# Graph attention edge stages: GpSimd's two rests per group of gathers become waits for TensorE's scores

## The edit

The two rests go, with their semaphore and their tile. From group 4 on, GpSimd waits before the gather of tile 3 until TensorE has made the scores of the preceding group (`s["scores"]` starts at 2, so g + 2 stands for group g - 1), and before the gather of tile 10 until TensorE has turned the finished scores of the preceding group.

```diff
@@ edges @@
-        pause = tmp("pause", [P, 4])
...
-        names = ("idx", "rest", "rows0", "rows1", "rows2", "pieces", "eattr0", "eattr1", "rel0", "rel1", "hotT", "part",
+        names = ("idx", "rows0", "rows1", "rows2", "pieces", "eattr0", "eattr1", "rel0", "rel1", "hotT", "part",
...
-            cst = v["cst"]
             pool.sem_inc(s_on, 1)
...
                     pool.wait_ge(s["msg"], 16 * g + k + 1)
+                    if g > 3 and k == 3:
+                        pool.wait_ge(s["scores"], g + 2)
+                    if g > 3 and k == 10:
+                        pool.wait_ge(s["turned"], g)
                     nc.gpsimd.indirect_dma_start(
                         out=rows[:, (16 * g + k) % RT, :], out_offset=None, in_=table[0:NP],
                         in_offset=bass.IndirectOffsetOnAxis(ap=idx[:, g % 3, k:k + 1], axis=0)).then_inc(s[f"rows{g % 3}"], 16)
-                    if k in (2, 9):
-                        rests = 2 * g + (k == 9)
-                        if rests > 0:
-                            pool.wait_ge(s["rest"], rests)
-                        nc.gpsimd.tensor_tensor(pause[:], row_iota[:, 1:5], cst[:, 1:2].broadcast_to((P, 4)), ALU.pow
-                                                ).then_inc(s["rest"], 1)
```

## The program it belongs to

```python
def gat_conv(x, src, dst, edge_attr, W, att_src, att_dst, W_e, att_e, bias, n_nodes):
    Hh, C = att_src.shape                      # 8 heads, 32 features each
    xp = (x @ W).reshape(-1, Hh, C)
    a_src = jnp.einsum('nhc,hc->nh', xp, att_src)
    a_dst = jnp.einsum('nhc,hc->nh', xp, att_dst)
    w_e = jnp.einsum('dhc,hc->dh', W_e.reshape(-1, Hh, C), att_e)
    alpha = jax.nn.leaky_relu(a_src[src] + a_dst[dst] + edge_attr @ w_e, NEG_SLOPE)
    m = jax.lax.stop_gradient(jax.ops.segment_max(alpha, dst, num_segments=n_nodes))
    ex = jnp.exp(alpha - m[dst])
    denom = jax.ops.segment_sum(ex, dst, num_segments=n_nodes)
    alpha = ex / (denom[dst] + 1e-16)
    msg = xp[src] * alpha[:, :, None]
    out = jax.ops.segment_sum(msg, dst, num_segments=n_nodes)
    return out.reshape(n_nodes, Hh * C) + bias
```

## Baseline

| | |
|---|---|
| time, median of 3 runs | 3483.14 us (3473.07 to 3484.37) |
| profiled execution: its own time, and its span | 3490.14 us, 3488.3 us |
| PE busy / DVE busy / ACT busy / POOL busy | 2531.1 / 2145.2 / 1133.7 / 2269.3 us |
| edge stages | about 120 to 1450 us and 1570 to 2865 us of the span |
| gathers (L710) | 1662, 1610.9 us busy, 969 ns each |
| rests (L717) | 208, 218.4 us busy, 1050 ns each |
| DMA queues | gathers 288.39 MB (queue of kind software_dynamic); two queues of kind instruction, 2.03 and 1.19 MB |

### One profiled run, no edit

The page is one execution under the profiler, slowest core; times in us unless marked ns, Lnnn a source line. Parts: engine busy times, 40 slices in busy tenths (PEclk is TensorE's granted clock), DMA queues, the critical chain, the costliest instruction groups (busy, mean ns, idle before and its releaser), DMA issues. The chain is left out here.

```text
span 3488.3 us, 58155 instructions
## 1 busy us (share of the span) xinstructions
PE 2531.1 (73%) x15613; PEld 2135.8 (61%) x15614; DVE 2145.2 (61%) x6397; ACT 1133.7 (33%) x3915; POOL 2269.3 (65%) x2475
## 2 busy tenths in 40 slices
PE   6477777678777787783777676767676766759897
PEld 4356666566666666653566565656565665648786
DVE  6366656666566665633666566656566667676565
ACT  3133333333333333540232233223232224532222
POOL 3676766667667676366766676767676763636665
PEclk9667877777777776885777677777677777969999
DMA  9644444444444444225454455445454542554433
GB/s 256 180 131 134 134 128 138 130 134 133 129 138 131 136 132 129 63 92 138 139 147 133 137 147 145 138 137 148 133 149 133 149 122 74 166 152 160 143 119 94
DMA packets 282289, 475.30 MB, mean 136 GB/s; under 512 B 69092, under 2 KB 191612, under 8 KB 282020
## 3 DMA queue, kind: packets, MB, share of 16 engines
q0 software_dynamic: 96816, 288.39, 29.5%
q1 hardware_dynamic: 120884, 137.12, 13.4%
q10 hardware_dynamic: 64320, 46.56, 4.2%
HBM read 398.19 MB, written 75.78 MB: 136 GB/s over the span
## 5 line engine op out<-in xcount | busy, mean ns | idle before, releaser
L710 POOL DMA_INDIRECT e_rows<-table,e_idx x1662 | 1610.9, 969 | 792.9 <-DVE e_msg L756 393.5
L1111 PE MATMUL e_ps_sum<-e_hot,e_msg 128*128 128x128 f32 x6656 | 1216.1, 335 | 268.5 <-issue 206.2
L1111 PEld LDWEIGHTS e_ps_sum<-e_hot,e_msg 128*128 128x128 f32 x6656 | 1079.9, 240 | 394.1 <-issue 335.9
L960 ACT ACTIVATE acc<-e_ps_sum 128x256 f32 x1664 | 641.1, 385 | 1555.2 <-remote 879.0
L756 DVE TENSOR_TENSOR e_msg<-e_rows,e_ps_pr 128x256 f32<-128x256 f32 x1664 | 657.1, 412 | 23.2 <-PE e_ps_pr L1102 6.1
L1091 PE MATMUL e_ps_al<-e_dst_score,e_hotT 128*128 x3328 | 358.4, 184 | 357.5 <-issue 351.8
L1091 PEld LDWEIGHTS e_ps_al<-e_dst_score,e_hotT 128*128 128x128 bf16 x3328 | 257.3, 103 | 453.4 <-issue 388.0
L745 DVE TENSOR_SCALAR e_hotT<-e_relb,pcolf 128x512 bf16<-128x512 bf16 x416 | 151.3, 364 | 378.5 <-remote 323.2
L731 DVE TENSOR_TENSOR e_hot<-e_ps_pr,rel 128x508 f32<-128x508 f32 x416 | 282.1, 678 | 0.0
L717 POOL TENSOR_TENSOR e_pause<-row_iota,cst 128x4 f32<-128x4 f32 x208 | 218.4, 1050 | 4.6
L777 DVE TENSOR_TENSOR e_al<-e_ps_al,e_rows 128x128 f32<-128x128 f32 (+1 forms) x124 | 31.3, 266 | 261.3 <-remote 252.1
(11 more groups left out here) (372 smaller groups left out, 3575.4 us busy)
## 6 DMA issues: line engine op xcount, KB each, us to landing
e_relb<-rel_rows SPq DMA_DIRECT2D x104, 512.0 KB
e_rows<-table,e_idx POOLq DMA_INDIRECT x1662
e_eattr<-in_edge_b SPq DMA_DIRECT2D x104, 128.0 KB
e_xT<-turned_x ACTq DMA_DIRECT2D x100, 128.0 KB
e_xr<-in_x ACTq DMA_DIRECT2D x100, 128.0 KB
node<-l_row SPq DMA_DIRECT2D x25, 512.0 KB, 3.1
table<-t_row SPq DMA_DIRECT2D x25, 276.0 KB, 4.5
table<-j_row SPq DMA_DIRECT2D x25, 276.0 KB, 2.4
```

The costliest lines, as they stand in the source:

```text
L710: nc.gpsimd.indirect_dma_start(out=rows[:, (16 * g + k) % RT, :], out_offset=None, in_=table[0:NP], in_offset=bass.IndirectOffsetOnAxis(ap ...
L960: nc.scalar.activation(acc[:, :, bass.ds(at[k + e], P)], ps_sum[pair % 3][:, e], ACT.Copy).then_inc(s["window"], 1)
L1111: op = nc.tensor.matmul(ps_sum[pair % 3][:, e, a], msg[:, (16 * g + k + e) % RM, a * P:a * P + P], hot[:, (4 * g + k // 4) % RH, (k + e) % ...
```

## Forecast, written ahead of the run

TensorE, with gaps, was taken to bound the edge stages. Nine gathers ending 1.23 us sooner in 52 pairs of groups gave at most 64 us; about half was kept, 33 us, so 3450 us, range 3375 to 3535 us.

## Timing with the edit

New time over old: 1.0204, so slower.

The change makes the kernel slower: 3551.75 us, median of nine runs (3531.08 to 3564.18), against 3480.13 us (3470.72 to 3486.53), a ratio of 1.0204, 95% interval 1.018 to 1.0229. The loss is clear of the noise; whether it is a little more or less than 2% is not. The prediction was 3450 us with a range up to 3535 us.

The account below looks back on a forecast made before the run.

Parts of the forecast that it names:

- the rests lie off the path: GpSimd in the edge stages: removing 208 rests frees 256 us, mostly hidden behind its 393.5 us wait for messages; 33 us gained.
- The number of bad stretches: Edge stages of both layers: TensorE's bad stretch beside nine gathers comes once in two groups, 52 pairs, at most 64 us.
- the new waits would rarely hold for long: GpSimd before gathers of tiles 3 and 10: the scores and turned scores waited for are ready before those gathers.
- The other side: Rests let TensorE catch up; if half of 208 go with half a us new gap each, about 3535 us; slower, chance 0.32.
- TensorE's bad stretch ends about two us after the last gather: Edge stage: TensorE executes single products until 2053.16 us, about two us after the last of nine gathers from 2040.17 us.
- late instructions: Edge stages: TensorE's bad stretches beside gathers without a gap were read as its instructions arriving late behind the gathers' traffic.

## Looking back

### Why the prediction was wrong

The main cause: the rests that were taken away shortened the kernel. Without the two rests, and with nothing in their place, the kernel took 1.0348 of the time before (1.0317 to 1.038), 3639.69 us against 3515.59 us. The two new waits bring back 1.4 points of it, and 2.0% are left.

- **The step that failed: that the rests lie off the path.** The prediction reckoned 256 us of GpSimd's time freed, most of it hidden behind its wait for messages, and a gain of 33 us, since a run of nine gathers would end 1.23 us sooner and TensorE's bad stretch with it. GpSimd did become 250 us less busy. But GpSimd's idle time costs nothing only if its work disturbs nobody. Late in a long run of gathers TensorE hardly advances: in the changed kernel it started 72 matmuls in the 7.5 us at the beginning of a run of twelve gathers, 17 in the 10.5 us that follow, although the granted clock was still 1.00 in the first 4 of these. The wait for messages, read as slack, is partly the result of this: TensorE stalls, VectorE stalls behind it, and then GpSimd has no messages. Without rests and waits it rose from 393.5 to 719.8 us.
- **The number of bad stretches** was also off. The prediction took runs of nine gathers to come once in two groups, 52 times, as in the stretch of layer 1 that it read. In the whole trace before the change there are 80 of them, 49 in layer 0 and 31 in layer 1.
- **Which rest.** With the rest after tile 9 alone the kernel took 1.0038 of the time before, with the rest after tile 2 alone 1.0177, with none 1.0348. So the one after tile 9 is worth 3.1 points by itself, the one after tile 2 1.7, and both together 3.5: they partly replace each other. This fits where GpSimd waited for messages before the change, 224.9 us ahead of the gathers of tiles 3 to 5 and 22.3 us ahead of those of tiles 10 to 12: after tile 2 the messages often make a break anyway. That this is the reason isn't shown.
- **That the new waits would rarely hold for long** was wrong too. They held some 70 times, 177 us in all (96.7 us before gathers of tile 3, 80.7 us before gathers of tile 10). Where I could follow one, it acts late: at 2072.63 us GpSimd had stood 2.70 us for the turned scores, but twelve gathers had run before, and TensorE had been behind since 2061.5 us. A rest stops GpSimd every time, ahead of the stall; such a wait stops it only once TensorE is late. With the rests kept, the same waits made the kernel 1.0146 times as long, so they are no gain of their own either.
- **The other side** was named: rests that let TensorE catch up, with a chance of 0.32 for a slower kernel. Its price, half of the 208 rests with half a us each, 52 us, was too small. Without rests and waits the loss is 124 us, 0.6 us for every one of the 208.
- **That TensorE's bad stretch ends about two us after the last gather** held in the stretch of the changed kernel that was followed: last gather over at 2069.93 us, waiting engines on their way at 2071.95 us. The reading behind it, late instructions, found no support: the larger of the two instruction queues moves 2.03 MB in 124 packets in both kernels, and near the stretch before the change its packets began at 2036.62 and 2067.99 us, neither at the end of the stretch at 2053 us; in the changed kernel they began at 2050.47 and 2078.09 us, outside the bad stretch from 2061.5 to 2072 us.

What stays open: what in the chip holds TensorE while gathers follow each other, whether its products or only the semaphores that tell of them are late, and why a break after tile 9 is worth so much. No run had a break of another kind, so that the rests help as pauses, and not by what they compute, is argued and not shown. Breaking the run of gathers is not the whole answer: with three rests in a group the slots of 1.25 us in which TensorE starts two matmuls or fewer fell from 554 to 364, and the kernel still took 1.0% longer, with VectorE's wait for the scores up from 252.1 to 455.0 us; and the rest after tile 9 alone leaves 80 runs of ten gathers and more, where the kernel before has none, at a loss of 0.4%.

### What to carry to other kernels

Idle time of an off-path engine is only free if the engine's work doesn't slow the one that sets the pace: before taking a brake off such an engine, look at what the pacing engine does while the other runs without a gap. An idle row "waits for messages" on a helper engine can be the echo of a stall that the helper itself caused. A wait for the slow engine's own progress, put in a brake's place, holds only once that engine is late; take out the brake alone and put in the wait alone to see what each is worth.

### What the runs showed of the hardware

While GpSimd issues gathers every 1.25 us, TensorE comes down, after some six to nine of them, to about a sixth of its rate (72 matmuls in 7.5 us, then 17 in 10.5 us), with the DMA engines 43% and 66% busy. Over the edge stages of the changed kernel it started, per 1.25 us, 7.3 to 9.8 matmuls beside the first four gathers of a run, 5.1 beside the seventh, 1.9 beside the ninth and 0.9 beside the twelfth. Half the bytes per gather (170.96 in place of 288.39 MB) leave this as it is: 79 matmuls in 8.5 us, then 16 in 8.5 us, at 112 and 107 GB/s. The page "SBUF — State Buffer" of the Trainium skill, section "Who interferes with whom", says of the SBUF ports that DMA doesn't contend with a compute engine and that PE waits on nobody. That halving the bytes leaves the fall as it is agrees with this. TensorE is nevertheless slow beside runs of gathers; by what way, no run here shows.

TensorE's records can run ahead of their effect by ten us: the turn stands in the timeline at 2061.32 us, and what waits for it starts at 2071.95 us. The page "Perfetto Trace Analysis" of the Trainium skill, section "Tensor Engine Instruction (MATMUL, LD_WEIGHTS)", says that the recorded end of a matmul is estimated and that its semaphore update follows only once PSUM has acknowledged the write; the trace agrees in kind, with a lag of 10.6 us between these two rows. In this stretch the stall shows as "remote" on the waiting engines, and as idle time of TensorE put down to "issue", 3.04 and 5.36 us, before whatever products come next. So a single "issue" row doesn't measure it: before the score products it fell from 351.8 to 261.6 us in a kernel that is 2% slower, while before the sums it rose from 206.2 to 288.5 us.
